# A cross-attention inside a two-layer decoder: keys and values of all batches projected up front, softmax on two slots

### Which function is being tuned?

```python
qp = q @ Wq.T
kv = latent_kv @ Wkv_expand.T
k, v = jnp.split(kv, 2, axis=-1)
scores = jnp.einsum('bhqd,bhkd->bhqk', qh, kh) * inv_sqrt_d
scores = jnp.where(causal, scores, jnp.finfo(scores.dtype).min)
attn = jax.nn.softmax(scores, axis=-1)
out = jnp.einsum('bhqk,bhkd->bhqd', attn, vh)
out = out.transpose(0, 2, 1, 3).reshape(b, sq, H)
return out @ Wout.T

x = x + _L0_attn_ref(_layernorm(x, axis=-1), L0_attn_W, L0_attn_b)
x = x + _L0_xattn_ref(_layernorm(x, axis=-1), ctx_512, ...)
```

### What does the change do?

Keys of a half are made by four wide matmuls, and go into a buffer for all 16 batches. The first half is made during the first layer norm, the second during the second. Values go into a buffer for all eight pairs: pair 0 in the first layer norm, 1 to 5 in the second, 6 and 7 after the queries. The context is no longer doubled by GpSimd; two matmuls with 64 columns each write the two halves of the partitions. Queries are made for a half at a time, by matmuls of 448 columns. Scores and probabilities have two slots; VectorE shifts pair i+1 before it normalises pair i. ScalarE takes over all copies out of PSUM that VectorE had. The loops are unrolled. The output projection of the first half is put between the last pairs. The first layer norm starts after four constants instead of six.

```diff
-        ctxp = sb("ctxp", [64, 2, 2, TP], where=p2)
         maskc = sb("maskc", [P, T], where=p2)
-        qp = sb("qp", [P, 4, 2, TP], where=p2)
-        kp = sb("kp", [P, 4, 2, TP], where=p2)
-        sc = sb("sc", [P, XH, T], where=p2)
         mxs = sb("mxs", [P, XH], where=p2)
-        sms = sb("sms", [P, XH], where=p2)
+        sms = sb("sms", [P, 2, XH], where=p2)
...
+        vp = sb("vp", [P, PAIRS, 2, XH, XDP], where=xa)
...
+        qp = sb("qp", [P, 4, B, TP], where=p2)
+        kp = sb("kp", [P, 4, B, T], where=p2)
+        sc = sb("sc", [P, 2, XH, T], where=p2)
+        pr = sb("pr", [P, 2, XH, TP], where=p2)
+        pt = sb("pt", [P, 8, P], where=p2)
+        oT = sb("oT", [P, 4, B, TP], where=p2)
...
+            def cross_keys(hf):
                 for m in range(4):
                     if hf == 1:
...
+                        pe.wait_ge(s_pact, 5 + m)
+                    pe.matmul(bank(4 + m), wxk[:, m * P:(m + 1) * P], half_keys(hf), start=True, stop=True).then_inc(x_km, 1)
+            def cross_vals(i, k):
+                for b in range(2):
+                    for e in range(2):
+                        mm = pe.matmul(PS[TP * e:TP * e + TP, k, b * C:(b + 1) * C], ctxs[:, 2 * i + b, :], wxv[:],
+                                       start=True, stop=True)
+                mm.then_inc(x_vm, 1)
+            def cross_queries(hf, m, k):
+                for c in range(KC):
+                    mm = pe.matmul(bank(k), wxq[:, c, m * P:(m + 1) * P], half(xn, c, hf), start=c == 0, stop=c == KC - 1)
                 mm.then_inc(x_qm, 1)
...
             def cross_scores(i):
-                pe.wait_ge(x_qc, i + 1)
-                pe.wait_ge(x_kc, i + 1)
-                if not isinstance(i, int) or i >= 1:
+                pe.wait_ge(x_qc, 4 * (i // 4) + 4)
+                if i >= 1:
                     pe.wait_ge(x_sr, i)
                 for c in range(4):
                     for r in range(4):
                         rows = slice(32 * r, 32 * r + 32)
                         for b in range(2):
                             mm = pe.matmul(PS[64 * b:64 * b + 64, 4 + r, TP * c:TP * c + T],
-                                           qp[rows, c, b, :], kp[rows, c, b, 0:T], start=True, stop=True)
+                                           qp[rows, c, 2 * i + b, :], kp[rows, c, 2 * i + b, :], start=True, stop=True)
                 mm.then_inc(x_sm, 1)
-            def cross_values(i, slot, ahead):
-
+            def cross_turn(i):
+                if i >= 1:
+                    pe.wait_ge(x_tc, i)
                 pe.wait_ge(x_pr, i + 1)
                 for m in range(8):
                     mm = pe.transpose(PS[:, m // 4, (m % 4) * P:(m % 4) * P + P],
-                                      pr[:, 2 * m:2 * m + 2, :], ident[:])
+                                      pr[:, i % 2, 2 * m:2 * m + 2, :], ident[:])
                 mm.then_inc(x_tm, 1)
-                pe.wait_ge(x_vc, ahead)
+            def cross_values(i):
+                if i >= 1:
+                    pe.wait_ge(x_oc, i)
                 pe.wait_ge(x_tc, i + 1)
-                pe.sem_inc(s_gate, 1)
                 for m in range(8):
                     for e in range(2):
                         r, c = m // 2, 2 * (m % 2) + e
                         for b in range(2):
                             rows = slice(64 * e, 64 * e + T)
                             at = (c // 2 * 2 + b) * T
-                            mm = pe.matmul(PS[32 * r:32 * r + 32, 2 + e, at:at + T], vp[rows, slot, b, 4 * c + r, :],
+                            mm = pe.matmul(PS[32 * r:32 * r + 32, 2 + e, at:at + T], vp[rows, i, b, 4 * c + r, :],
                                            pt[rows, m, 64 * b:64 * b + T], start=True, stop=True)
                 mm.then_inc(x_om, 1)
...
+            def cross_out(hf, m):
+                for c in range(4):
+                    mm = pe.matmul(bank(4 + 2 * hf + m), wxo[:, c, m * P:(m + 1) * P], half(oT, c, hf),
+                                   start=c == 0, stop=c == 3)
+                mm.then_inc(x_wm, 1)
+            pe.wait_ge(s_const, 4)
+            ln_pe(pe, 0)
+            pe.wait_ge(s_w2, 16 * 6)
+            cross_keys(0)
+            pe.wait_ge(s_cen, 2)
+            cross_vals(0, 0)
+            pe.wait_ge(s_w1, 32)
+            for hf in range(2):
+                pe.wait_ge(s_xn, hf + 1)
+                for m in range(4):
+                    if hf == 0:
+                        pe.wait_ge(x_kc, m + 1)
+                    else:
+                        pe.wait_ge(s_pact, m + 1)
+                    for c in range(KC):
+                        mm = pe.matmul(bank(4 + m), w0[:, c, m * P:(m + 1) * P], half(xn, c, hf),
+                                       start=c == 0, stop=c == KC - 1)
+                    mm.then_inc(s_par, 1)
+            pe.wait_ge(x_vc, 1)
+            ln_pe_mean(pe, 1, 0)
+            cross_keys(1)
+            ln_pe_mean(pe, 1, 1)
+            ln_pe_var(pe, 1, 0)
+            ln_pe_var(pe, 1, 1)
+            pe.wait_ge(s_cen, 4)
+            cross_vals(1, 0)
+            cross_vals(2, 1)
+            pe.wait_ge(s_std, 4)
+            cross_vals(3, 2)
+            cross_vals(4, 3)
+            pe.wait_ge(x_vc, 2)
+            cross_vals(5, 0)
+            pe.wait_ge(s_xn, 3)
+            for m in range(4):
+                pe.wait_ge(x_kc, 5 + m)
+                cross_queries(0, m, 4 + m)
+            cross_scores(0)
+            pe.wait_ge(x_vc, 6)
             pe.wait_ge(s_xn, 4)
...
+            cross_queries(1, 0, 0)
+            cross_scores(1)
+            cross_queries(1, 1, 1)
+            cross_scores(2)
+            cross_queries(1, 2, 2)
+            cross_queries(1, 3, 3)
+            pe.wait_ge(x_qc, 6)
+            cross_vals(6, 0)
+            cross_vals(7, 1)
+            pe.wait_ge(x_vc, PAIRS)
+            for i in range(PAIRS):
+                cross_turn(i)
+                if i + 3 < PAIRS:
+                    cross_scores(i + 3)
+                if i == 7:
+                    cross_out(0, 1)
+                if i == 0:
+                    pe.wait_ge(x_qc, 8)
+                cross_values(i)
+                if i == 5:
+                    pe.wait_ge(x_sr, PAIRS)
+                    pe.wait_ge(x_oc, 4)
+                    cross_out(0, 0)
+            pe.wait_ge(x_oc, PAIRS)
+            for m in range(KC):
+                cross_out(1, m)
...
+            def cross_copy_k(n):
+                act.wait_ge(x_km, n + 1)
+                act.copy(kp[:, n % 4, HB * (n // 4):HB * (n // 4) + HB, :].rearrange("p b t -> p (b t)"), PS[:, 4 + n % 4, 0:NT]).then_inc(x_kc, 1)
+            def cross_copy_v(i, k):
+                act.wait_ge(x_vm, i + 1)
+                act.copy(vp[:, i, :, :, 0:XD], PS[:, k, :].rearrange("p (b h d) -> p b h d", b=2, h=XH)).then_inc(x_vc, 1)
+            def cross_copy_q(hf, m, k):
+                act.wait_ge(x_qm, 4 * hf + m + 1)
+                act.copy(qp[:, m, HB * hf:HB * hf + HB, 0:T], bank(k)).then_inc(x_qc, 1)
+            act.wait_ge(s_const, 4)
             ln_act(act, 0)
+            for n in range(4):
+                cross_copy_k(n)
+            act.wait_ge(s_const, 7)
+            cross_copy_v(0, 0)
             act.wait_ge(s_w1, 32)
             for hf in range(2):
                 if hf == 1:
...
                     o = (gate_s, val_s)[m // 2][:, m % 2, :]
                     act.activation(o, PS[:, 4 + m, 0:NT], (ACT.Sigmoid, ACT.Tanh)[m // 2],
                                    bias=b0[:, m:m + 1]).then_inc(s_pact, 1)
+            for n in range(4, 8):
+                cross_copy_k(n)
             ln_act(act, 1)
...
             def cross_exp(i):
                 act.wait_ge(x_sh, i + 1)
-                act.activation(pr[:, :, 0:T], sc[:], ACT.Exp).then_inc(x_ex, 1)
+                if i >= 2:
+                    act.wait_ge(x_tm, i - 1)
+                act.activation(pr[:, i % 2, :, 0:T], sc[:, i % 2, :, :], ACT.Exp).then_inc(x_ex, 1)
             def cross_copy_pt(i):
                 act.wait_ge(x_tm, i + 1)
+                if i >= 1:
+                    act.wait_ge(x_om, i)
                 act.copy(pt[:], PS[:, 0:2, :].rearrange("p k (m n) -> p (k m) n", n=P)).then_inc(x_tc, 1)
-            cross_copy_qv(0, 0)
+            def cross_copy_o(i):
+                act.wait_ge(x_om, i + 1)
+                for e in range(2):
+                    ins = act.copy(oT[:, e::2, 2 * i:2 * i + 2, 0:T],
+                                   PS[:, 2 + e, 0:4 * T].rearrange("p (c b t) -> p c b t", c=2, b=2))
+                ins.then_inc(x_oc, 1)
+            for i in range(1, 6):
+                cross_copy_v(i, (i - 1) % 4)
+            for m in range(4):
+                cross_copy_q(0, m, 4 + m)
+            cross_copy_q(1, 0, 0)
             cross_exp(0)
...
+            for m in range(1, 4):
+                cross_copy_q(1, m, m)
+            for i in (6, 7):
+                cross_copy_v(i, i - 6)
```

(108 more changed lines are left out.)

17 lines of the change are left out of this document (removed).

### What did one profiled run look like?

The page is one execution under the profiler, slowest core; times in us unless marked ns, Lnnn a source line. Parts: engine busy times, 40 slices in busy tenths (PEclk is TensorE's granted clock), DMA queues, the critical chain, the costliest instruction groups (busy, mean ns, idle before and its releaser), DMA issues.

```text
span 1449.2 us, 29509 instructions
## 1 busy us (share of the span) xinstructions
PE 1186.2 (82%) x11128; PEld 580.1 (40%) x11128; DVE 1017.0 (70%) x1339; ACT 568.1 (39%) x901; POOL 492.4 (34%) x326
## 2 busy tenths in 40 slices
PE   6787899786555557676999989999999999999981
PEld 3576444334444445442444323333333333333340
DVE  4665567478798999735566667777777777788348
ACT  3222211345565667621232224444444444444410
POOL 1000000400000000002644527777777777776500
PEclk9786899978676777888999969999999999999995
DMA  7000000031222222112111100000000000000000
GB/s 241 1 1 1 0 1 1 0 80 51 55 68 69 68 68 80 30 62 68 51 51 51 36 11 11 12 11 11 11 11 11 14 17 11 11 0 0 1 11 26
DMA packets 39062, 47.53 MB, mean 33 GB/s; under 512 B 14092, under 2 KB 29484, under 8 KB 38996
## 3 DMA queue, kind: packets, MB, share of 16 engines
q1 hardware_dynamic: 38740, 46.55, 11.5%
q10 hardware_dynamic: 256, 0.03, 0.0%
HBM read 40.72 MB, written 3.72 MB: 31 GB/s over the span
## 4 chain that ended last, share of the span: by engine, by line
PE 38%; POOL 19%; DVE 18%; issue 16%; ACT 7%; POOLq 1%; DMA 0%; DVEq 0%; ACTq 0%; SPq 0%
POOL psm L601 7%; POOL psm L604 4%; PE PS L994 4%; PE PS L1003 3%; PE PS L1077 3%; PE PS L1099 2%; DVE rotc L1651 2%; POOL kvr L591 2%; PE PS L1067 2%; DVE rotb L1651 2%; PE PS L1014 2%; PE PS L891 2%; POOL kvr L592 2%; POOL kvp L586 1%; PE PS L758 1%
## 5 line engine op out<-in xcount | busy, mean ns | idle before, releaser
L1423 ACT ACTIVATE pe<-PS 125x448 f32<-125x448 f32 x384 | 202.6, 547 | 267.1 <-PE PS L1068 253.8
L1777 DVE TENSOR_REDUCE rmp<-PS 112x1 f32<-112x500 f32 x384 | 234.7, 672 | 56.5 <-PE PS L1054 56.5
L1077 PE MATMUL PS<-pe,kvr 125*64 125x448 f32 x768 | 187.2, 567 | 3.3 <-ACT pe L1423 3.3
L601 POOL TENSOR_TENSOR psm<-pe 125x896 f32<-125x896 f32 x64 | 135.0, 2110 | 121.2 <-ACT pe L1423 120.7
L891 PE MATMUL PS<-rotc,rotb 64*64 64x56 f32 x4096 | 97.9, 273 | 66.8 <-DVE sq L1661 57.9
L1067 PE MATMUL PS<-qb,khi 128*125 128x448 f16 x384 | 149.8, 390 | 2.2 <-DMA qb<-rmn 2.2
L604 POOL TENSOR_TENSOR psm<-psm,pe 125x896 f32<-125x896 f32 x64 | 133.0, 2078 | 41.4 <-ACT pe L1423 39.1
L1068 PE MATMUL PS<-qb,klo 65*125 65x448 f16 x384 | 136.7, 356 | 0.0
L570 POOL MEMSET pick<- 128x128 f32 x1 | 0.2, 209 | 390.4 <-DVE xT L1716 390.4
L891 PEld LDWEIGHTS PS<-rotc,rotb 64*64 64x64 f32 x4096 | 93.0, 185 | 83.9 <-issue 83.8
L1054 PE MATMUL PS<-khi,qb 64*112 64x500 f16 x384 | 112.1, 430 | 3.6 <-DVE qb L1769 3.2
(11 more groups left out here) (299 smaller groups left out, 2051.5 us busy)
## 6 DMA issues: line engine op xcount, KB each, us to landing
frac<-time_scratch SPq DMA_DIRECT2D x64, 224.0 KB, 3.7
kvx<-in_ctx_dram SPq DMA_DIRECT2D x16, 375.0 KB
uh<-ua SPq DMA_DIRECT2D x32, 64.0 KB, 3.3
lwq<-in_Lwq_dram SPq DMA_DIRECT2D x16, 128.0 KB, 2.0
lwo<-in_Lwo_dram SPq DMA_DIRECT2D x16, 128.0 KB, 2.1
y_scratch<-yo SPq DMA_DIRECT2D x64, 28.0 KB
yT<-y_scratch SPq DMA_DIRECT2D x4, 448.0 KB, 4.7
lwc<-in_Lwc_dram SPq DMA_DIRECT2D x16, 96.0 KB, 2.0
```

Source lines behind the costliest of these rows:

```text
L601: g.tensor_tensor(psm[:, k % 2, :, :], tiles[0], tiles[1], ALU.add).then_inc(c_pa, 1)
L1077: mm = pe.matmul(PS[DC * hf:DC * hf + DC, 6, 0:NT], kvr[:, slot, j, DC:2 * DC], pe3[:, (2 * j + hf) % 6, :], start=j == 0, stop=j == KT - 1)
L1423: act.activation(pe3[:, n % 6, :], PS[0:KP, 3 + n % 3, 0:NT], ACT.Exp).then_inc(c_ex, 1)
L1777: v.tensor_reduce(rmp[:, n:n + 1], PS[0:2 * T, n % 3, 0:S // 3], AX, ALU.max).then_inc(c_mr, 1)
```

### How fast was the old version?

| stretch (us from the start) | what it is | PE busy | DVE busy | ACT busy | clock |
|---|---|---|---|---|---|
| 0 to 20.0 | loads, first layer norm | 8.29 | 6.20 | 5.62 | 1.00 |
| 20.0 to 34.0 | first mixing layer's projection | 13.84 | 7.28 | 5.40 | 0.88 |
| 34.0 to 48.4 | second layer norm | 6.89 | 9.59 | 5.00 | 0.96 |
| 48.4 to 71.5 | first two pairs begin | 19.74 | 15.06 | 6.43 | 0.57 |
| 71.5 to 127.5 | pairs in turn | 45.78 | 38.38 | 16.26 | 0.85 |
| 127.5 to 143.4 | last pair | 10.13 | 7.65 | 3.56 | 0.56 |
| 143.4 to 157.2 | output projection | 13.80 | 1.89 | 0.00 | 0.89 |

### What was predicted before the run?

It took a ring of engines to bound the cross-attention, with VectorE alone pacing it afterwards. First scores at 58.5 us, last normalisation at 108.7 and an 18.3 us tail gave 127.0 against 157.14, 30 us less: 1422 us, range 1414 to 1433.

### Faster or slower?

The kernel now needs 2.7% less time.

The changed kernel takes 1413.7 us (median of four runs, 1410.98 to 1414.55) against 1452.11 us before: a ratio of 0.9733, with a 95% interval of 0.9716 to 0.975.

What follows compares the result with a forecast made beforehand.

Steps and rivals of the forecast that it cites:

- the ring: Cross-attention pairs: engines waiting on one another in turn, neither VectorE (38.38 of 56.00 us) nor TensorE (45.78) full.
- VectorE alone would set the pace, at 6.15 us a pair: Cross-attention pairs: VectorE's own softmax work, 7.16 us less 1.01 us of waiting, sets the pace; TensorE's share stays just under.
- The microsecond of stalls: Cross-attention pairs: 1 us of stalls added to eight pairs at 6.15 us, putting the last normalisation at 108.7 us.
- The forecast of 58.5 us for the end of the first scores: Ahead of the pairs: first scores end at 58.5 us, from 48.3 us with 2 us of values and 6.9 us of queries.
- 2 us of values over: Ahead of the first queries: TensorE still has 2 us of the five pairs' values to finish from 48.3 us.
- The forecast of 18.3 us from the last normalisation to the end of the output projection: Stage's tail: transposes 1.97, output block 3.4, values 2.15, copy 0.9, two blocks 6.9, hold-up about 3, together 18.3 us.
- 3 us of hold-up by the output block at pair 5: Stage's tail: the output block put in at pair 5 holds TensorE up by about 3 us.
- the terms of TensorE: TensorE's share of a pair: transposes 1.97, scores about 1.0, values about 2.15, handover about 1 us; queries 6.9 us a half.
- The only remark on the clock: Ramp: TensorE at the low clock makes queries cost 12 us instead of 7, ending the stage 5 to 8 us later.
- everything behind the stage would only move: After the output projection: everything should only move, with the stage ending 30 us sooner.
- The rival that was named: Pairs: TensorE's program order stops the slots overlapping; about 14 us a pair in series, about 1465 us; chance of slower 0.03.
- the forecast of 127.0 us: End of the output projection: 108.7 us for the last normalisation plus an 18.3 us tail, against 157.14 us before.

### Why the kernel became faster, and why the prediction was too cautious

**The main cause.** The pairs of batches come 5.97 us apart, where they came 9.9 and 11.0 us apart in turn, 10.3 on the mean. From the first scores to the last normalisation that makes 31.6 of the 40.0 us that the stage is shorter. Before, three things stood on VectorE beside its softmax in a pair: 1.5 us of waiting for scores that TensorE could only make after the pair's projections (2.5 us in every second pair, where it waited for keys too), 1.0 us of waiting for the exponential, and about 1.2 us of copies out of PSUM. The change took away all three, and VectorE now works without a gap. Each was tested from the changed kernel. With the projections' matmuls issued in the ring again, TensorE is full and a pair takes 7.62 us; the stage ends 14.3 us later. With one pair softmaxed after the other and scores two pairs ahead, VectorE waits 1.02 us again and a pair takes 7.07 us; the stage ends 14.5 us later. With the copies of the outputs back on VectorE a pair takes 6.56 us, and the stage ends 4.8 us later.

The three amounts, 1.65, 1.10 and 0.59 us a pair, need not add up, and no run puts all three back together. Their sum is 3.3 us, a pair lost 4.4. A further part is likely the granted clock, 0.85 in the old pairs: in one of them the transposes took 1.93 us, the values 2.14 and the queries 2.87, where the run with the projections back, at a clock of 1.00, had 1.09, 1.33 and 2.05. That is 2.5 us a pair on the engine that made VectorE wait. No run holds the clock down with the rest in place, so how much of the gain is the clock stays open.

**The projections had to go somewhere cheap.** Moving keys and values out of the ring pays only because they went into TensorE's idle time. With the same matmuls between the second layer norm and the queries, the ring kept its 5.97 us, but the stage ended 31.2 us later, and the kernel kept 0.6% of its gain of 2.7%. There they ran at a granted clock of 0.50, which is the 1.2 GHz level, and took 23.1 us; in the norms they took 3.27, 1.08, 3.27 and 4.54 us, 12.2 together, at a clock of 1.00.

**The forecast that VectorE alone would set the pace, at 6.15 us a pair.** Right. It is 5.97 us: the 6.15 was read from the first scale to the end of the normalisation, and at the end of the shift and of the normalisation a record runs 0.08 us into the start of the next (1.09 us long, 1.01 us from start to start). The microsecond of stalls put on top did not come. Together 2.3 us over eight pairs.

**The forecast of 58.5 us for the end of the first scores.** They ended at 55.0, 3.5 us sooner, and within 0.2 us of that in every variant that left this part alone. The forecast left 2 us of values over when the norm was ready, and there were none; it put 6.9 us on a half's queries, and they took 6.28; and it started from the old 48.3 us, where the norm's first half is now ready at 47.1. The mixing layer's projection had become 1.6 us shorter (12.29 instead of 13.91 us): keys made in the idle time ahead of it kept the clock at 1.00. With the keys and values taken out of that idle time it took 14.78 us, behind a gap of 4.46 us.

**The forecast of 18.3 us from the last normalisation to the end of the output projection.** This tail took 14.2 us in the profiled execution, the largest error, 4.1 us. Its parts were put at 3 us of hold-up by the output block at pair 5, 1.97 for the transposes, 3.4 for a block, 2.15 and 0.9 for values and copy, and 6.9 for two blocks; they took 1.89, 0.93, 3.10, 1.33 and 0.69, and 6.28. The hold-up is a matter of the execution: with only GpSimd's later casts moved, the same matmuls met a clock of 0.61 in that block, the hold-up was 4.76 us and the tail 17.1. Without the hold-up the tail was put at 15.3 us and took 12.3 in both.

**The step that failed: the terms of TensorE were priced at the old clock.** They were read from rows of the kernel before at a granted clock of 0.56 to 0.89, while the change fills idle time that came ahead of those rows. In the changed kernel the clock is 1.00 up to 66.8 us and, in the profiled execution, from 94.5 to 117.1 us. Of the 9.9 us by which the stage ended before the forecast, about 5 are such terms: 1.0 in the transposes, 0.8 in the values, 0.9 in three output blocks, 0.6 in the queries, 0.4 in the first scores and 1.2 in a norm that was ready sooner. The other 5 are the 2 us of values left over that were not, the 2.3 us of the pace and the stalls, and 1.1 us of hold-up, less some small waits. The only remark on the clock named the opposite risk, slower queries in the ramp. The Trainium skill, page "TensorE: Matmul & The Clock Gate", section "Loop structure matters more than you think", says that the loop nest decides whether matmuls stay at the full clock. The rows ahead of the pairs agree: moving keys and values changed the projection behind them from 12.29 to 14.78 us. The end of the stage agrees only in part, since the same matmuls had 1.00 there in one execution and less in another.

**The forecast that everything behind the stage would only move.** Wrong by 3.7 us, in the other direction. A product of the fourth layer norm, two SBUF inputs on VectorE, took 6.14 us instead of 1.80, and ended 0.95 us after the last of GpSimd's casts; the product of the other half took 1.09 instead of 2.06, which gives 1.0 us back. With the casts held back the first product took 1.09 us too, and the part behind the stage was 5.2 us shorter. So the change gained 40.0 us in its stage and gave 3.7 back where two engines met, some 115 us later.

**The rival that was named, pairs in series at about 14 us,** did not come. (By the forecast's own terms such a series would have ended the stage some 32 us later than before and the kernel near 1485 us; the 1465 us given for it counts on 20 us of savings that its sum does not have.) A mechanism of this kind is real: with one pair after the other and scores three pairs ahead, TensorE stood 5.83 us a pair at scores whose buffer VectorE freed only after an exponential that stood behind TensorE's next transposes. The pairs in the middle then took 10.3 to 11.1 us, and the kernel 1452.31 us, as before the change.

**In sum,** 3.5, 2.3 and 4.1 us make the 9.9 us by which the output projection ended before the forecast of 127.0 us, and with 3.7 us given back the sum is 1414.7 us, where the profiled execution took 1414.55. The medians fell by 38.4 us, the profiled executions by 36.4; what makes the difference between executions no trace shows. That the time came out only 0.3 us below the range is luck: two errors of opposite sign met, and without the loss in the fourth layer norm it would have been about 1410 us.

### What carries over to other kernels?

Work that depends on nothing in a ring belongs in an engine's idle time ahead of the ring, and it pays twice there on TensorE, because it also holds the granted clock for what follows. When a change fills idle time, price TensorE's terms from rows at the clock level that will then hold, not from rows behind the gap that goes away. Where gaps remain, as in the pairs here, the level behind them can differ between executions, so give the terms there both prices. How far one engine runs ahead and the order in which another takes its instructions are one decision: after changing either, follow the circle of waits once round.

### What did the runs show of the hardware?

TensorE can be busy without a gap and stay at the low level. With keys and values between the norm and the queries it worked 23.10 of 23.10 us, on matmuls of 64 rows, at a granted clock of 0.50; behind a gap of 4.41 us it had started low. The same matmuls ran at 1.00 in the changed kernel, where the clock was already up when they began. Of the page "TensorE: Matmul & The Clock Gate" of the Trainium skill, section "Why this matters for your kernels", the advice to keep the engine busy without a break did not suffice here.

The same matmuls behind the same gap can meet either level. After 2.37 us without work a pair's transposes took 1.06 us in the changed kernel; after 2.38 us, at the same 76.77 us, they took 1.94 us in the run that differs from it only in when GpSimd's casts come, some 155 us later.

A VectorE instruction with two SBUF inputs can be held for several GpSimd instructions in a row. The product started while GpSimd scaled its weights (232.25 us), and its record ends at 238.39 us, 0.95 us after the second of two casts that came behind the scaling: 5.05 us longer than its 1.09 us alone. In the kernel before it started at nearly the same point, 9.44 us after GpSimd's memset of dtc (262.94 to 272.38 us), against 9.43 us in the changed kernel (222.82 to 232.25), and it took 1.80 us, ahead of most of the first cast, which took 1.55 us instead of 1.03. The Trainium skill, page "SBUF — State Buffer", section "Who interferes with whom", says that issue order decides who blocks, and that VectorE with two SBUF inputs contends with GpSimd instructions that read SBUF. That the two contend agrees; that the waiting side can miss the hand-over between two instructions is how these rows read. The changed kernel and the five variants of it in which the casts kept their place all show 6.14 to 6.16 us in their profiles. With the casts held back the product started at the same point once more (9.43 us after the memset) and went ahead of the last scaling, which took 1.70 us instead of 0.91. Why it got through there and in the kernel before, and not in the other six, is open; the scaling had begun 2.43 us ahead of it in the kernel before, and 2.51 us in the other two.
